# Output projection weights of a transformer layer, loaded in three parts instead of one

## The diff under test

The load of `wo_s` is split by what it overwrites: pairs 4 to 7 are loaded as pair 5 begins (the V weights are dead since pair 4), pairs 0 and 1 as pair 6 begins, pairs 2 and 3 where the one load was. Each part has a semaphore, and an `O` tile sums the pairs in the order 4, 5, 6, 7, 0, 1, 2, 3, waiting for a part just ahead of its first use.

```diff
+            def wo_load(p, n):
+                e.dma_start(bass.AP(wo, p * E, [[NP * E, 128], [E, n], [1, E]]),
+                            bass.AP(wo_d, p * 128 * E, [[E, 128], [128 * E, n], [1, E]])).then_inc(sem[f"d_wo{p}"], 16)
...
+                if (p, qb, kb) == (5, 0, 0):
+                    e.wait_ge(sem["fl_pe"], AT["V", 1, 31] + 1)
+                    wo_load(4, 4)
+                if (p, qb, kb) == (6, 0, 0):
+                    e.wait_ge(sem["fl_pe"], AT["Q", 6, 3] + 1)
+                    wo_load(0, 2)
                 if half(g):
                     clear(g)
 
             e.wait_ge(sem["fl_pe"], AT["Q", 7, 3] + 1)
-            e.dma_start(bass.AP(wo, 0, [[NP * E, 128], [E, NP], [1, E]]),
-                        bass.AP(wo_d, 0, [[E, 128], [128 * E, NP], [1, E]])).then_inc(sem["d_wo"], 16)
+            wo_load(2, 2)
...
-                        e.wait_ge(sem["d_wo"], 16)
                         e.wait_ge(sem["fe_dve"], AT["T", 7, a // 4] + 1)
-                        for p in range(NP):
+                        for p in (4, 5, 6, 7, 0, 1, 2, 3):
+                            if p % 4 == 0 or p == 2:
+                                e.wait_ge(sem[f"d_wo{p}"], 16)
                             i = e.matmul(bank[:, :], attnT[:, p * TOK + a * 128:p * TOK + (a + 1) * 128],
-                                         wo[:, p * E + b * 512:p * E + (b + 1) * 512], start=(p == 0), stop=(p == NP - 1))
-                            if p == NP - 1:
+                                         wo[:, p * E + b * 512:p * E + (b + 1) * 512], start=(p == 4), stop=(p == 3))
+                            if p == 3:
                                 i.then_inc(sem["fl_pe"], 1)
                             yield
```

More of the change, by code:

```diff
@@ L283, in build_program @@
     names = (
-        "d_c d_wk0 d_wk1 d_wv d_wo d_x0 d_x1 d_x2 d_x3 d_x4 d_x5 d_x6 d_x7 d_st0 d_st1 d_st2 d_st3 d_sp0 d_sp1 d_sp2 d_sp3 "
+        "d_c d_wk0 d_wk1 d_wv d_wo4 d_wo0 d_wo2 d_x0 d_x1 d_x2 d_x3 d_x4 d_x5 d_x6 d_x7 d_st0 d_st1 d_st2 d_st3 d_sp0 d_sp1 d_sp2 d_sp3 "
         "d_w1 d_w2 d_ob d_xr0 d_xr1 d_xr2 d_b1 d_b2 d_l1 d_l2 d_out0 d_out1 d_out2 "
```

## The program it belongs to

```python
qkv = jnp.einsum('bse,ehd->bshd', x, qkv_w) + qkv_b        # B=4, S=4096, E=1024, H=16, D=64
probs = jax.nn.softmax(causal(q @ k.T / sqrt(64)))
attn = jnp.einsum('bhqk,bkhd->bqhd', probs, v)
attn = jnp.einsum('bqhd,hde->bqe', attn, out_w) + out_b    # the output projection
x = _layernorm(x + attn)
h = bitlinear(layernorm(x), w1, b1)                        # ternary weights, 8-bit activations, 4096 wide
h = bitlinear(layernorm(gelu(h)), w2, b2)
x = _layernorm(x + h)
```

## Where the time went without the edit

| what | value |
|---|---|
| time, median of 3 | 1439.97 us (1437.65 to 1440.58) |
| the profiled execution: its time | 1439.56 us |
| its span on the core shown, core 0 | 1437.4 us (all cores 1432.0 to 1437.4) |
| PE, DVE, ACT, POOL busy | 86%, 61%, 54%, 12% |
| PE L523 (output projection matmul), mean | 411 ns |
| last background tile done on VectorE, last Q tile evacuated | 686.0 us, 689.0 us |
| SyncE issues w1s, three xr, w2s | 688.87, 691.43, 693.88 to 699.9 us |
| wkq_s load, 512 KB | median 8.3 us to landing |
| VectorE idle for the background tiles' fetches, whole span | 6.7 us |

### One profiled run, no edit

How to read it: one execution, slowest core, us unless ns; L and a number is a source line. 1 busy time by engine, 2 the same in 40 slices (tenths; PEclk the granted TensorE clock), 3 DMA queues, 4 the chain that set the end, 5 groups by cost and what they waited for, 6 DMA issues and landing times.

```text
span 1437.1 us, 30998 instructions; the slowest of 8 cores (1432.0 to 1437.4 us)
## 1 busy us (share of the span) xinstructions
PE 1257.4 (87%) x10500; PEld 637.8 (44%) x10500; DVE 869.7 (61%) x1237; ACT 781.9 (54%) x1058; POOL 171.8 (12%) x271
## 2 busy tenths in 40 slices
PE   3899999999999999999558847498999999999896
PEld 1444555555455555545324413244444444444442
DVE  1322257667565565747224526678888888888874
ACT  0245668778687787979535612244444444444441
POOL 3000000000000000000023321011111111121111
PEclk9999999999999999999679978799999999999998
DMA  9921147777455554626852271000000000000000
GB/s 137 151 67 14 33 104 201 202 210 228 104 136 122 140 149 108 188 75 170 208 168 73 60 158 33 1 15 16 15 16 16 16 16 16 15 28 18 16 15 30
DMA packets 45936, 125.30 MB, mean 87 GB/s; under 512 B 4704, under 2 KB 21088, under 8 KB 44128
## 3 DMA queue, kind: packets, MB, share of 16 engines
q1 hardware_dynamic: 34272, 101.84, 25.2%
q0 software_dynamic: 11376, 19.40, 9.4%
q10 hardware_dynamic: 144, 2.10, 0.5%
HBM read 125.94 MB, written 16.78 MB: 99 GB/s over the span
## 4 chain that ended last, share of the span: by engine, by line
PE 65%; DVE 14%; issue 8%; DMA 7%; POOL 3%; ACT 2%; DVEq 0%; POOLq 0%; ACTq 0%; SPq 0%
PE pf L488 14%; PE psA L643 12%; PE psS L540 11%; PE pf L498 9%; PE psA L566 8%; PE psS L626 7%; DMA xr<-xq 3%; DVE hp L917 3%; DMA wo_s<-wo 3%; PE pf L523 2%; DVE q L962 2%; DMA wv_s<-wv 1%; POOL st L404 1%; PE pf L608 1%; ACT ptb L684 1%
## 5 line engine op out<-in xcount | busy, mean ns | idle before, releaser
L684 ACT ACTIVATE ptb<-psS 128x1024 bf16<-128x1024 f32 (+7 forms) x640 | 546.9, 876 | 241.0 <-PE psS L540 129.1
L566 PEld LDWEIGHTS psA<-vv,ptb 128*128 128x128 bf16 x4352 | 214.7, 98 | 153.4 <-issue 41.5
L643 PE MATMUL psA<-w2s,q2T 128*128 128x512 fp8e4 x1024 | 249.1, 388 | 26.4 <-ACT q2T L696 26.4
L488 PE MATMUL pf<-xT,wkq_s 128*128 128x512 bf16 x768 | 237.5, 389 | 26.0 <-DMA xT<-xt 18.7
L566 PE MATMUL psA<-vv,ptb 128*128 128x65 bf16 x4352 | 240.4, 194 | 16.8 <-DVE ptb L860 8.8
L540 PE MATMUL psS<-qT,kT 64*128 64x512 bf16 (+7 forms) x1280 | 228.6, 353 | 15.5 <-ACT ptb L684 11.7
L626 PE MATMUL psS<-w1s,q1T 128*128 128x512 fp8e4 x1024 | 231.9, 386 | 2.8 <-ACT q1T L696 2.8
L711 ACT ACTIVATE gt<-hp 128x1024 bf16<-128x1024 f32 x64 | 67.7, 1058 | 168.6 <-DVE hp L917 168.6
L626 PEld LDWEIGHTS psS<-w1s,q1T 128*128 128x128 bf16 x1024 | 100.9, 99 | 124.4 <-issue 10.9
L643 PEld LDWEIGHTS psA<-w2s,q2T 128*128 128x128 bf16 x1024 | 96.7, 99 | 127.7 <-issue 36.5
L498 PE MATMUL pf<-wv_s,xT 128*128 128x512 bf16 x512 | 137.1, 385 | 7.0 <-DVE vv L803 3.7
(11 more groups left out here) (86 smaller groups left out, 1028.0 us busy)
## 6 DMA issues: line engine op xcount, KB each, us to landing
stage<-w1t SPq DMA_DIRECT2D x64, 512.0 KB, 5.5
stage<-w2t SPq DMA_DIRECT2D x64, 512.0 KB, 5.5
xT<-xt POOLq DMA_DIRECT2D x8, 1024.0 KB, 43.0
wspill<-tern SPq DMA_DIRECT2D x64, 128.0 KB, 2.7
xr<-xq SPq DMA_DIRECT2D x16, 512.0 KB, 3.9
out<-xr SPq DMA_DIRECT2D x16, 512.0 KB, 2.6
wkq_s<-wkq POOLq DMA_DIRECT2D x8, 512.0 KB, 8.9
w1s<-wspill SPq DMA_DIRECT2D x4, 1024.0 KB, 15.6
```

Source lines behind the costliest of these rows:

```text
L488: i = e.matmul(bank[:, :], wkq[:, o:o + 128], x, start=(ec == 0), stop=(ec == EC - 1))
L566: i = e.matmul(psA[:, h * 512 + c * 65:h * 512 + (c + 1) * 65], ptb[:, po:po + 128], vv[:, vo + 65 * h:vo + 65 * (h + 1)], start=(kb == 0 ...
L643: r = e.matmul(psA[:, nn * 512:(nn + 1) * 512], q2T[:, cc * 128:(cc + 1) * 128], w2s[:, cc * E + nn * 512:cc * E + (nn + 1) * 512], start= ...
L684: e.activation(bass.AP(ptb, (g % 3) * 1024 + noff(g), [[3 * 1024, 128], [512, 2], [1, w]]), bass.AP(psS[g % 2], noff(g), [[1024, 128], [51 ...
```

## Timing with the edit

Change in run time: -1.2%.

The time after is 1421.26 us (median of 4, 1420.88 to 1424.96) against 1440.28 us before (median of 4): ratio 0.9883, 95% interval [0.9871, 0.9895]. That is 19.0 us less by the medians, and 1421.0 was forecast. The profiled execution took 1421.48 us, its cores 1412.1 to 1419.8. Some executions run some per cent longer, with a lower granted clock on one half of the chip: the ratios and their intervals leave these out, the medians do not.

A forecast was written before the change was run, and what follows sets the result against it. With TensorE's 26 us wait for output weights gone, residual rows queued with FFN weights were taken to bound the start of the output projection. Sum: 1440 - 20 (later steps shifted) + 1 (early fetches) = 1421 us, range 1412 to 1429.

The forecast's parts named there:

- The wait of 26 us goes.: Start of head pair 7: TensorE's 25.96 us wait for the output-projection weights disappears.
- The quarter left lands near 702 us, in 8.3 us like a load of that size in an earlier stretch.: Late quarter of the output weights, at pair 7: lands near 702 us, before TensorE asks for it.
- Then the residual rows bind.: After the wait: first residual biased at 712 us, first tile evacuated at 714 (22 us earlier), second power at 730.5.
- From there the steps follow as before, shifted by 20 us.: From GpSimd's second power on: the same steps follow, so the rest of the span comes 20 us earlier.
- The early loads cost 1 us in pairs 5 and 6.: Pairs 5 and 6: fetches sharing engines with VectorE's background tiles cost an estimated 1 us.
- a cost of several us, by which the kernel would have become slower: Rival, pairs 5 and 6: early loads delay background tiles, TensorE stalls beyond its gain, 1445 us; chance of slower 0.03.

## Looking back

### Why the prediction was right, but for the landing of the last part and the size of the steps behind it

The main cause: the 26 us in which TensorE stood still for the output weights are gone, because three quarters of their load left the stretch in which the FFN weights keep the 16 DMA engines full; the kernel is 19.0 us faster (1440.28 to 1421.26, ratio 0.9883 [0.9871, 0.9895]). The queue of residual rows and FFN weights holds back most of the rest: with the rows put ahead of those weights 5.0 us more came out. With the load cut and reordered but left in its place the kernel kept all but 1.4 us of its time (ratio 0.999 [0.998, 1.0]), so it is the place of the load that counts.

- **The wait of 26 us goes.** Right. The first output matmul of core 0 moved from 731.06 to 705.90 us, and what it waits for now is a VectorE evacuation, 1.1 us.
- **The quarter left lands near 702 us, in 8.3 us like a load of that size in an earlier stretch.** Wrong: it took 15.6 us on core 0 and landed at 706.8 (14.9 to 18.7 us on the eight cores). The price was read from rows where only the background tiles used the engines; here FFN weights fill them. That is 0.9 us after TensorE's first output matmul (705.90). It cost nothing, because the sum takes these two pairs last and TensorE asked for them only at 710.6 us; on the core with the slowest load 0.7 us were left. The Trainium skill, DMA: Bandwidth & Descriptors, section "Issuing engines are not separate DMA queues", says that transfers issued by different engines run on the same 16 DMA engines and interleave. The trace agrees: the load has GpSimd's queue to itself and still takes 1.9 times as long beside SyncE's weights.
- **Then the residual rows bind.** Right in kind: on all eight cores the first evacuation now waits for GpSimd's bias of the first residual row. In size it is right for core 0, from whose rows it was worked out, and too large for the mean. On core 0 the output weights' share of the engines between 688 and 760 us fell from 19.7% to 5.0%, the 10.6 us that were worked out, and the second FFN weights landed 10.3 us faster; the first residual row was biased at 712.3 us (712 was said, though two thirds of 10.6 us, by which it was reckoned, are 7 us and not the 6 that were taken), the first tile evacuated at 714.7 (714), the fourth residual row landed at 728.9 (728), the second power started at 731.3 (730.5). As mean of the cores the first residual row came 2.5 us earlier where 6 were said, the first tile 19.0 where 22 were said, the second power 17.1 where 20 were said. Why the row gained less on the other cores stays open, but for 1 us by which their last Q tiles came later.
- **From there the steps follow as before, shifted by 20 us.** Right in kind, a little too large: the first FFN matmul came 18.3 us earlier as mean of the cores, 19.3 counted from the last Q tile (20 was said), and the end of the span also 18.3. The stretch from the second power to the first FFN matmul was not quite as before, it became 1.2 us shorter. That the time came within 0.3 us of the 1421 is in part luck: steps that gained 2 to 3 us less than said as mean of the cores, 1.2 us that came back behind them, and a median of the slowest cores that fell by 19.0 where the traces have 18.3.
- **The early loads cost 1 us in pairs 5 and 6.** The last Q tile was indeed evacuated 1.0 us later in the change's trace, but with the early loads added to the kernel before it came 0.2 us earlier and the ratio was 1.0004 [0.9993, 1.0015]. A cost of 1 us can neither be shown nor excluded; a cost of several us, by which the kernel would have become slower, is excluded.

That the queue holds the rest was tested from two sides. With only half of the load moved, TensorE waited 4.9 to 8.7 us for weights again, 7.0 as mean, but the kernel was just 3.7 us slower than the change by the ratios, since that wait ran beside the one for the first residual row. With the first residual rows fetched ahead of the FFN weights and the second FFN weights behind later rows, the kernel took 1415.99 us against 1420.97 for the change on the same chip, 5.0 us less, and the first evacuation waited for TensorE alone. Moving only the second FFN weights started the second power 4.4 us earlier, of which the time showed 1.6 us with overlapping intervals; what that part is worth by itself stays open. What the new order of the sum is worth beside early loads was not tried; the trace only says that the order puts 3.8 us (706.8 to 710.6) between the last landing and its use on core 0, and 0.7 to 3.9 us on the eight cores.

### What to carry to other kernels

A load that must wait for space can be cut by what it overwrites: each part goes as soon as its place is dead, and the sum takes the late part last. Before counting the removed wait as gain, ask what stands in the same fetch queue and which buffer is wanted next: here 26 us of wait gave 19, and 5 of the other 7 came with a new order in the fetch queue. Take the price of a transfer from a stretch with the same traffic, and give small rows that are needed soon a place ahead of large weights that are not.

### What the runs showed of the hardware

- The same 512 KB through GpSimd's queue took 8.3 us as a median (wkq_s, beside the background tiles) and 15.6 us (wo_s, core 0; 14.9 to 18.7 on the eight cores) beside FFN weights that kept the engines' share at 0.98 to 1.02. Taking the other three quarters away sped up SyncE's queue by about the engine time that they had held: on core 0 10.3 us of landing for 10.6 us of engine time, as mean of the cores 9.4 for 10.4.
- TensorE's clock does not return with its work at once. The table of stretches of the change, core 0 (columns: stretch, length, busy time and count of PE, PEld, DVE, ACT and POOL, granted clock, DMA share, GB/s):

```profile
692.00:696.00 4.00, 2.97 (x38) 1.81 (x35) 1.04 (x3) 3.23 (x5) 0.00 (x0) 0.71 1.00 378
696.00:700.00 4.00, 3.40 (x41) 2.00 (x38) 1.20 (x4) 1.77 (x5) 0.00 (x0) 0.50 1.02 238
...
704.00:708.00 4.00, 2.89 (x19) 1.37 (x17) 0.75 (x1) 1.52 (x2) 0.00 (x0) 0.50 0.98 282
708.00:712.00 4.00, 4.00 (x29) 1.75 (x28) 0.00 (x0) 2.05 (x2) 0.00 (x0) 0.66 1.01 322
712.00:716.00 4.00, 3.26 (x34) 1.61 (x33) 1.26 (x2) 2.97 (x3) 3.71 (x2) 1.00 1.03 341
```

  The granted clock falls from 1.00 to 0.50, from the 2.4 to the 1.2 GHz level, between 692 and 696 us, a stretch in which TensorE is busy for 2.97 of 4.00 us, and it is back at 2.4 GHz between 708 and 712, where TensorE is busy all the time. Before the change this low stretch reached to 735 us, across the idle wait. At either time the first output matmuls run at the low level, 634 against 379 ns for each of the first few. So the change does not spare them this cost. It has a second low stretch, 0.60 between 728 and 732 us, after TensorE had stood idle for 2.35 us up to 726.66; what that costs was not measured.
